# A 256 KB load moved from ScalarE's DMA queue to SyncE's, behind the loads already queued there

## The chip, the core and the metric

The kernel runs on one core of a Trainium2 chip. The metric is device time in microseconds (us), from one launch. PE is TensorE, ACT is ScalarE, DVE is VectorE, POOL is GpSimd, SP is SyncE, which in this kernel does nothing but wait on semaphores and issue DMAs. ACT can issue DMAs too, between its own instructions. Both queues are served in the order in which their engine issues, and the kernel's order on every engine is written out by hand.

## What is computed

Two graph layers with layer norm in front and a residual around each, on x of (8, 2048, 128) and an adjacency of (2048, 2048):

```python
h = jnp.maximum(_layernorm(x, axis=-1), 0.0)
x = x + relu(einsum('nm,bmo->bno', eye - d_inv_sqrt * relu((A + A.T) / 2) * d_inv_sqrt, h @ W0))
h = jnp.maximum(_layernorm(x, axis=-1), 0.0)
x = x + diag(adj) @ (h @ W1[0]) + triu(adj, 1) @ (h @ W1[1]) + tril(adj, -1) @ (h @ W1[2]) + bias
```

## The kernel before

The batch of 8 is cut into two halves of 4 (`HB`), and a tile of one half is 128 nodes by 4 x 128 features, 128x512 in fp32 (256 KB). There are 16 node blocks (`NB`). After an opening stage (row sums, first half's layer norm) come 64 steps c = 0 to 63, each one row block of a 2048-wide product: steps 0 to 15 are layer 0 on the first half, 16 to 31 layer 0 on the second half, 32 to 63 layer 1. Each value is held as a high and a low part, so a product is three matmuls (L490 to L492); a step has 16 blocks k of them, in four quarters q.

Only steps 0 to 15 matter for the change, since they do more than multiply. Beside the product of step c they build the symmetric adjacency strip of step c+1: SP loads a quarter of rows (`R`, L234) and a quarter of columns (`C`, L241), PE transposes the rows (L392), ACT copies them out (L540), DVE adds them to the columns (L712), ACT makes the high part `Lh` (L550) and at once issues the store of the sum to `s_dram` (L552), DVE makes the low part `Ll` (L718). The next load into the same quarter of `C` waits for that store (`st_s[q]`).

They also prepare the second half of the batch, one 256 KB tile `xp` a step. In step c: DVE takes the statistics of `xp` (L695, `np_st`), POOL the inverse root (L910), DVE the negative mean (L705), ACT normalises in place (L620), PE transposes it into `psZ` (L423, `turn(xp, yT)`, after block k = 11), ACT copies the high part `yTh` out (L640), DVE the low part (L859), and in the next step PE multiplies by W0. There is one `xp` buffer, so the tile of step c+1 can be loaded once the transpose of step c is done (semaphore `yT`). That load is the one that the change moves. `psZ` is shared with the transposed tile of the first half: `turn(xp, yT)` also waits for `hTh` (L627) and `hTl` (L849) having been read out of it.

SP's order in step c: R and C of strip c+1, quarter 3; the store of `AT` to `at_dram` (L274, 1088 KB); R and C of strip c+2, quarter 0; R and C of quarter 1; `xe` (L286, 256 KB); R and C of quarter 2. Waits come ahead of each: R for `rT` (the transposes of the rows that it overwrites), C for `llo` and `st_s[q]`, `at_dram` for `mk_ok`, `xe` for `x1_ok`. A wait that isn't met holds everything behind it.

The DVE takes the statistics at the start of its step, right after the last quarter's sum, and it too runs its list in order.

Of the kernel before, what the change touches and what calls it, by code (L numbers as in the profile page):

```python
# [14 lines left out]
NB = N // P  # L15
# [25 lines left out]
def wait(eng, sem, value):  # L41

    if isinstance(value, int) and value <= 0:
        return
    eng.wait_ge(sem, value)
# [24 lines left out]
def build(nc, x, adj, w_l0, w_l1, bias, out):  # L70
# [6 lines left out]
    xv = x.rearrange("(h b) (n p) f -> h n p b f", b=HB, p=P)  # L77
# [5 lines left out]
    with ctx:  # L83
        def sb(name, shape, dt=F32, at=ctx):
            return at.enter_context(nc.sbuf_tensor(name, shape, dt))

        def sems(*names):
            return [ctx.enter_context(nc.semaphore(n)) for n in names]
# [26 lines left out]
        with ExitStack() as layer0:  # L115
# [14 lines left out]
        xp = sb("xp", [P, W])  # L130
# [27 lines left out]
        ld_w, ld_diag, ld_bias, ld_xe, ld_xp, st_g, ld_g2, ld_lx = sems(  # L158
            "ld_w", "ld_diag", "ld_bias", "ld_xe", "ld_xp", "st_g", "ld_g2", "ld_lx")
# [11 lines left out]
        yT, yThi, yTlo, yw_ok = sems("yT", "yThi", "yTlo", "yw_ok")  # L171
# [24 lines left out]
        def blocks(ap):  # L196
            return ap.rearrange("p (b f) -> p b f", f=F)
# [6 lines left out]
        def step_wait(eng, sem, value):  # L204

            eng.wait_ge(const0, 1)
            wait(eng, sem, value)
# [5 lines left out]
        def _(sp):  # L213
# [50 lines left out]
            def body(t):  # L264
                c = t.c
                p = c % 2
                nxt = Step(t.i, c + 1)
                if c > L1:
                    store_out(t)
                if c < LAST - 1:  # L270
                    load_next(nxt, NQ - 1)
                if c < NB:
                    step_wait(sp, mk_ok, t.of(1, 1))
                    sp.dma_start(strip(at_dram, t, 0), AT[:, p, :]).then_inc(st_at[p], 16)  # L274
                for q in range(1, NQ):
                    if c < LAST - 2:
                        load_next(Step(t.i, c + 2), q - 1)
                    if q == 1 and c >= L1 + 2:
                        load_t(t)
                    if q == 2 and c < L1:  # L280
                        step_wait(sp, x1_ok, t.of(1, 0))
                        if c < NB:
                            src = xv[0, bass.ds(t.of(1, 0), 1)]
                        else:
                            src = xv[1, bass.ds(t.of(1, -NB), 1)]
                        sp.dma_start(blocks(xe[:, :]), src.rearrange("o p b f -> (o p) b f")).then_inc(ld_xe, 16)  # L286
                    if q == 2 and L1 <= c < LAST - 1:
                        step_wait(sp, lxl_ok, t.of(1, 1 - L1))
                        load_lx(nxt)
                        step_wait(sp, g2l_ok, t.of(1, 1 - L1))  # L290
                        load_g2(nxt)
                    if q == 3 and NB - 1 <= c < L1 + NB - 1:

                        if c == NB - 1:
                            sp.wait_ge(yT, NB)
                        else:
                            step_wait(sp, gpre_lo, t.of(1, 1 - NB))

                        if c >= L1 + 2:
                            sp.wait_ge(st_g, 16 * L1)  # L300
                        sp.dma_start(xp[:, :], strip(g_dram, t, NB - 1)[:, 0:W]).then_inc(ld_xp, 16)
                if L1 <= c < L1 + 2:
                    load_t(t)
                if c == L1 - 1:
                    load_lx(nxt)
                    load_g2(nxt)
# [17 lines left out]
            def store_out(t):  # L324

                step_wait(sp, o_ok, t.of(1, -L1))
                if t.c <= L1 + NB:
                    dst = ov[0, bass.ds(t.of(1, -L1 - 1), 1)]
                else:
                    dst = ov[1, bass.ds(t.of(1, -L1 - NB - 1), 1)]  # L330
                pp = (t.c - 1) % 2
                sp.dma_start(dst.rearrange("o p b f -> (o p) b f"), blocks(x1[:, pp, :])).then_inc(st_o[pp], 16)

            run_steps(sp, body)
            store_out(Step(None, LAST))
            for p in range(2):
# [173 lines left out]
        def _(act):  # L510
# [77 lines left out]
            def body(t):  # L588
                c = t.c
                pe_ = (c - 1) % 2  # L590
                nxt = Step(t.i, c + 1)
                if c:
                    split_hi(t, NQ - 1)
                if c >= L1:
                    wait(act, ld_lx, t.of(16, 16 * (1 - L1)))
                    wait(act, acc1, t.of(1, -L1))
                    A(lxh[:, :], lx[:, :], ACT.Copy).then_inc(lxh_ok, 1)
                    wait(act, ld_g2, t.of(16, 16 * (1 - L1)))
                    wait(act, slot_hi, t.of(1, -L1))
                    A(g2h[:, :], g2[:, :], ACT.Copy).then_inc(g2h_ok, 1)  # L600
                if c < NB - 1:
                    copy_T(nxt, 0)
                if c < LAST - 1:
                    split_hi(nxt, 0)
                if 1 <= c <= L1:
                    wait(act, z_ok, t.of(1, 0))
                    if c >= 3:
                        wait(act, st_t[pe_], t.pair(-1, 16))
                    elif c == 1:
                        act.wait_ge(wlo_ok, 1)  # L610
                    A(x1[:, pe_, :], z[:, :], ACT.Relu, scale=cur_e[:, 2:3]).then_inc(r1_ok, 1)
                if 1 <= c <= NB:
                    wait(act, yw_ok, t.of(1, 0))
                    A(Yh[:, bass.ds(t.of(1, -1), 1), :], psW[:, :].rearrange("p (o w) -> p o w", o=1), ACT.Copy,
                      scale=cur_e[:, 0:1]).then_inc(prep_hi, 1)
                if c < NB:
                    wait(act, p_nm, t.of(1, 1))
                    for b in range(HB):
                        f = slice(b * F, (b + 1) * F)
                        last = A(xp[:, f], xp[:, f], ACT.Relu, bias=npn.nm[:, b:b + 1], scale=npn.rs[:, b:b + 1])  # L620
                    last.then_inc(p_h, 1)
                elif c < L1 + NB:
                    prep(t)
                if 2 <= c < L1 + 2:
                    wait(act, hT, t.of(1, -1))
                    wait(act, g_ok, t.of(4, -8))
                    A(hTh[:, :], psZ[:, :], ACT.Copy).then_inc(hThi, 1)  # L627
                if c < NB - 1:
                    copy_T(nxt, 1)
                if c < LAST - 1:  # L630
                    split_hi(nxt, 1)
                if c < NB - 1:
                    copy_T(nxt, 2)
                if c < NB:
                    wait(act, yT, t.of(1, 1))
                    wait(act, yw_ok, t.of(1, 0))
                    if c < NB - 1:
                        act.dma_start(blocks(xp[:, :]), xv[1, bass.ds(t.of(1, 1), 1)]
                                      .rearrange("o p b f -> (o p) b f")).then_inc(ld_xp, 16)
                    A(yTh[:, :], psZ[:, :], ACT.Copy).then_inc(yThi, 1)  # L640
                if 2 <= c < L1 + 2:
                    gev_out(t, 0)
                    gev_out(t, 1)
                if c < LAST - 1:
                    split_hi(nxt, 2)
                if 1 <= c <= L1:
                    wait(act, e_nm, t.of(1, 0))
                    wait(act, hT, t.of(1, -1))
                    for b in range(HB):
                        f = slice(b * F, (b + 1) * F)  # L650
                        last = A(h2[:, f], x1[:, pe_, f], ACT.Relu, bias=ne.nm[:, b:b + 1], scale=ne.rs[:, b:b + 1])  # L651
                    last.then_inc(h2_ok, 1)
                if 2 <= c < L1 + 2:
                    gev_out(t, 2)
                    gev_out(t, 3)
                if c >= L1:
                    slot(t)
                if c < NB - 1:
                    copy_T(nxt, 3)
                if 2 <= c < L1 + 2:  # L660
                    wait(act, tev, t.of(4, -8 + 4))
                    act.dma_start(strip(t_dram, t, 2), x1[:, c % 2, :]).then_inc(st_t[c % 2], 16)
                    wait(act, gev, t.of(4, -8 + 4))
                    act.dma_start(strip(g_dram, t, 2), g12[:, :, :].rearrange("p k w -> p (k w)")).then_inc(st_g, 16)
# [352 lines left out]
```

## Time and profile before

| | us |
|---|---|
| median of three runs | 995.62 (994.29 to 997.95) |
| profiled execution, its time | 995.62 |
| profiled execution, its span | 993.9 |
| PE busy | 940.1 (95%) |
| DVE busy | 570.6 (57%) |
| ACT busy | 501.3 (50%) |
| POOL busy | 289.3 (29%) |

The span runs from the first to the last instruction of the profiled execution; 1.7 us of its time lie outside it. Busy time leaves out waiting and the issuing of DMAs. An engine with a q behind it (SPq, ACTq) is its sequencer: the instruction that issues a DMA. "Landed" is the time from the issue of a DMA to its last semaphore event.

### The profile page before, as it was taken

How to read it: one execution, taken by the hardware profiler on the slowest of the kernel's cores; microseconds unless marked ns; L12 is line 12 of the kernel's file. 1: busy time of each engine (PE TensorE's matmuls, PEld its weight loads, DVE VectorE, ACT ScalarE, POOL GpSimd, SP SyncE). 2: the span in 40 equal slices, each digit the busy share in tenths (PEclk: the TensorE clock that was granted, in tenths of full speed). 3: DMA queues.
4: the chain of work that ended last, by engine and by line, in shares of the span. 5: the costliest groups of instructions: out<-in, count | busy, mean ns of one | idle time of the engine just before them, and what ended most of it. 6: DMA issues, size and time to landing. Idle time of an engine off the chain costs nothing.

```text
span 993.9 us, 17630 instructions
## 1 busy us (share of the span) xinstructions
PE 940.1 (95%) x4614; PEld 790.7 (80%) x4614; DVE 570.6 (57%) x1491; ACT 501.3 (50%) x1058; POOL 289.3 (29%) x289
## 2 busy tenths in 40 slices
PE   4787799999999999999999999999999999999998
PEld 4776688878878788888888887788888888888886
DVE  5996777667677676656666655453333433334342
ACT  5986566666656665445454554443343433333331
POOL 4776143433434334344443442111111100000000
PEclk9877899999999999999999999999999999999999
DMA  8995689889998987556565555675666655555552
GB/s 234 320 331 158 200 286 309 306 294 299 306 320 287 310 302 237 173 153 171 171 190 169 171 158 181 181 222 182 187 188 187 193 169 160 170 162 168 168 156 75
DMA packets 181210, 213.73 MB, mean 215 GB/s; under 512 B 13616, under 2 KB 116016, under 8 KB 178992
## 3 DMA queue, kind: packets, MB, share of 16 engines
q1 hardware_dynamic: 154816, 167.36, 55.8%
q10 hardware_dynamic: 26352, 45.88, 12.9%
q8 instruction: 18, 0.29, 0.1%
q14 instruction: 24, 0.20, 0.1%
HBM read 145.04 MB, written 68.16 MB: 215 GB/s over the span
## 4 chain that ended last, share of the span: by engine, by line
PE 84%; issue 5%; ACT 3%; POOL 3%; DVE 2%; DMA 1%; ACTq 1%; SPq 0%; DVEq 0%; POOLq 0%
PE psAcc L490 21%; PE psAcc L492 21%; PE psAcc L491 21%; PE psG L461 3%; PE psA L392 3%; PE psG L463 2%; PE psG L462 2%; PE psZ L423 2%; POOL colacc L918 2%; PE psA L404 1%; ACT yTh L640 1%; PE psW L364 1%; POOL n_rs L910 1%; PE psW L363 1%; PE psAcc L504 1%
## 5 line engine op out<-in xcount | busy, mean ns | idle before, releaser
L550 ACT ACTIVATE Lh<-C 128x512 fp32r<-128x512 f32 x256 | 161.4, 631 | 286.3 <-PE psAcc L492 236.2
L490 PE MATMUL psAcc<-Xh,Lh 128*128 128x512 f32 x512 | 208.0, 406 | 5.4 <-DVE Xl L777 4.7
L492 PE MATMUL psAcc<-Xh,Ll 128*128 128x512 f32 x512 | 201.9, 394 | 0.0
L491 PE MATMUL psAcc<-Xl,Lh 128*128 128x512 f32 x512 | 201.5, 394 | 0.0
L490 PE MATMUL psAcc<-Yh,Lh 128*128 128x512 f32 x512 | 200.9, 392 | 0.0
L492 PE MATMUL psAcc<-Yh,Ll 128*128 128x512 f32 x512 | 200.3, 391 | 0.0
L491 PE MATMUL psAcc<-Yl,Lh 128*128 128x512 f32 x512 | 200.0, 391 | 0.0
L721 DVE TENSOR_TENSOR Ll<-C,Lh 128x512 fp32r<-128x512 f32 x128 | 90.8, 711 | 143.6 <-ACT Lh L550 143.5
L490 PEld LDWEIGHTS psAcc<-Xh,Lh 128*128 128x128 f32 x512 | 97.7, 191 | 23.7 <-issue 6.3
L492 PEld LDWEIGHTS psAcc<-Xh,Ll 128*128 128x128 f32 x512 | 97.1, 190 | 21.3
L492 PEld LDWEIGHTS psAcc<-Yh,Ll 128*128 128x128 f32 x512 | 96.1, 188 | 20.2
L491 PEld LDWEIGHTS psAcc<-Xl,Lh 128*128 128x128 f32 x512 | 97.8, 191 | 17.8
L491 PEld LDWEIGHTS psAcc<-Yl,Lh 128*128 128x128 f32 x512 | 96.2, 188 | 18.9
L490 PEld LDWEIGHTS psAcc<-Yh,Lh 128*128 128x128 f32 x512 | 96.2, 188 | 18.7
L718 DVE SCALAR_TENSOR_TENSOR Ll<-C,Lh 128x512 fp32r<-128x512 f32 x128 | 95.9, 749 | 22.2 <-ACT Lh L550 19.6
L585 ACT ACTIVATE g<-psG 128x256 f32<-128x256 f32 x128 | 43.0, 377 | 68.4 <-DVE x L797 67.6
L976 POOL TENSOR_TENSOR x<-x,biasb 128x512 f32<-128x512 f32 x32 | 44.1, 1379 | 99.6 <-ACT h L651 99.6
L970 POOL TENSOR_TENSOR Yl<-xp,Yh 128x512 f32 (+1 forms) x16 | 20.7, 1292 | 162.6 <-ACT Yh L674 162.6
L910 POOL TENSOR_TENSOR ne_rs<-ne_ve,mhalf 128x4 f32<-128x4 f32 x32 | 44.8, 1400 | 75.5 <-DVE ne_ve L702 75.5
L797 DVE SCALAR_TENSOR_TENSOR x<-psG,cur_g,x 128x128 f32<-128x128 f32 x128 | 42.1, 347 | 40.0 <-PE psG L463 39.6
L712 DVE TENSOR_TENSOR C<-AT,C 128x512 f32<-128x512 f32 x64 | 46.9, 733 | 22.3 <-ACT AT L540 22.3
L540 ACT ACTIVATE AT<-psA 128x512 f32<-128x512 f32 x64 | 37.6, 590 | 43.2 <-PE psA L392 43.2
(124 smaller groups left out, 1469.8 us busy)
## 6 DMA issues: line engine op xcount, KB each, us to landing
C<-at_dram SPq DMA_DIRECT2D x128, 256.0 KB, 2.7
at_dram<-AT SPq DMA_DIRECT2D x16, 1088.0 KB, 5.5
R<-in_adj SPq DMA_DIRECT2D x64, 256.0 KB, 6.4
C<-in_adj SPq DMA_DIRECT2D x64, 256.0 KB, 4.8
s_dram<-C ACTq DMA_DIRECT2D x64, 256.0 KB, 4.3
g_dram<-g ACTq DMA_DIRECT2D x32, 512.0 KB, 4.2
C<-s_dram SPq DMA_DIRECT2D x64, 256.0 KB, 3.7
xe<-in_x SPq DMA_DIRECT2D x32, 256.0 KB, 3.7
```

What stands on the lines that cost most here:

```text
L490: mm(acc, lh, rh[:, k, :], start=k == 0, stop=False)
L491: mm(acc, lh, rl[:, k, :], start=False, stop=False)
L492: mm(acc, ll, rh[:, k, :], start=False, stop=c < L1 and k == NB - 1).then_inc(used, 1)
L540: A(AT[:, s.c % 2, q * Q:(q + 1) * Q], psA[:, q % 2, :], ACT.Copy).then_inc(at_ok, 1)
L550: A(Lh[:, q, :], C[:, q, :], ACT.Relu if s.c < L1 else ACT.Copy).then_inc(lhi, 1)
L585: A(g12[:, :, b * F:(b + 1) * F], psG[:, b % 2, F:3 * F].rearrange("p (k f) -> p k f", k=2), ACT.Copy).then_inc(gev, 1)
L712: V.tensor_tensor(C[:, q, :], AT[:, s.c % 2, q * Q:(q + 1) * Q], C[:, q, :], ALU.add).then_inc(S_ok, 1)
L718: V.scalar_tensor_tensor(out=Ll[:, q, :], in0=C[:, q, :], scalar=0.0, in1=Lh[:, q, :].bitcast(F32), op0=ALU.max, op1=ALU.subtract).then_in ...
L721: V.tensor_tensor(Ll[:, q, :], C[:, q, :], Lh[:, q, :].bitcast(F32), ALU.subtract).then_inc(llo, 1)
L797: V.scalar_tensor_tensor(out=x1[:, t.c % 2, f], in0=psG[:, b % 2, 0:F], scalar=cur_g[:, 3:4], in1=x1[:, t.c % 2, f], op0=ALU.mult, op1=ALU ...
L910: return G.tensor_tensor(out=out, in0=base, in1=exponent, op=ALU.pow)
L976: G.tensor_tensor(out=blocks(x1[:, pe_, :]), in0=blocks(x1[:, pe_, :]), in1=biasb[:, :].unsqueeze(1).to_broadcast([P, HB, F]), op=ALU.add) ...
```

## The change

The 15 loads of `xp` from `x` (tile of step c+1, in step c, for c = 0 to 14) are no longer issued by ACT ahead of its copy of `yTh`, but by SP, behind the `xe` load and ahead of R and C of strip c+2, quarter 2. SP waits for `yT` itself. The first load of `xp` (L260) was on SP already. Nothing else is altered.

```diff
                         sp.dma_start(blocks(xe[:, :]), src.rearrange("o p b f -> (o p) b f")).then_inc(ld_xe, 16)
+                    if q == 2 and c < NB - 1:
+
+                        step_wait(sp, yT, t.of(1, 1))
+                        sp.dma_start(blocks(xp[:, :]), xv[1, bass.ds(t.of(1, 1), 1)]
+                                     .rearrange("o p b f -> (o p) b f")).then_inc(ld_xp, 16)
                     if q == 2 and L1 <= c < LAST - 1:
...
                 if c < NB:
                     wait(act, yT, t.of(1, 1))
                     wait(act, yw_ok, t.of(1, 0))
-                    if c < NB - 1:
-                        act.dma_start(blocks(xp[:, :]), xv[1, bass.ds(t.of(1, 1), 1)]
-                                      .rearrange("o p b f -> (o p) b f")).then_inc(ld_xp, 16)
                     A(yTh[:, :], psZ[:, :], ACT.Copy).then_inc(yThi, 1)
```

On SP, in step 1 of the program, this stood in a row before:

```order
L234 DMA R<-in_adj 128x512 [waits rT,const0]
L241 DMA C<-in_adj 128x4x128 [waits const0,st_s1,llo]
L286 DMA xe<-in_x 128x4x128 [waits x1_ok,const0]
L234 DMA R<-in_adj 128x512 [waits rT,const0]
L241 DMA C<-in_adj 128x4x128 [waits const0,st_s2,llo]
```

and this stands there now:

```order
L234 DMA R<-in_adj 128x512 [waits rT,const0]
L241 DMA C<-in_adj 128x4x128 [waits const0,st_s1,llo]
L286 DMA xe<-in_x 128x4x128 [waits x1_ok,const0]
L290 DMA xp<-in_x 128x4x128 [waits yT,const0]
L234 DMA R<-in_adj 128x512 [waits rT,const0]
L241 DMA C<-in_adj 128x4x128 [waits const0,st_s2,llo]
```

The `xp` load has come in behind the C load that waits for `st_s1`, and takes the place that the R load of quarter 2 had.

On ACT, in the body of the first loop (L45 and the ISA rows are register arithmetic and waits), this stood before:

```order
L540 ACTIVATE AT<-psA 128x512 [waits rT]
L638 ISA [waits yw_ok,yT]
L638 DMA xp<-in_x 128x4x128
L640 ACTIVATE yTh<-psZ 128x512
L45 REGISTER_ALU
```

and this stands there now:

```order
L545 ACTIVATE AT<-psA 128x512 [waits rT]
L642 ACTIVATE yTh<-psZ 128x512 [waits yw_ok,yT]
L45 REGISTER_ALU
```

The copy of `yTh` carries the two waits itself, and follows the copy of `AT` directly.

## Rows read from the trace of the kernel before

**Rows 1.** Busy time by stretch: steps 0 to 15, and the rest
```profile
core 0: us, PE busy (x) PEld busy (x) DVE busy (x) ACT busy (x) POOL busy (x), PEclk, DMA share, GB/s
119.00:383.00 264.00, 253.67 (x1390) 213.88 (x1390) 189.40 (x563) 162.95 (x343) 102.42 (x133) 1.00 0.88 297
383.00:993.90 610.90, 602.99 (x2730) 502.40 (x2728) 292.19 (x663) 251.85 (x503) 119.04 (x84) 1.00 0.57 173
```

**Rows 2.** Timeline near 258 us, all engines: start, us, engine, instruction, [idle before]
```profile
254.54 0.58 ACT L627 ACTIVATE hTh<-psZ 128x512 fp32r<-128x512 f32 x1
255.02 0.59 ACT L540 ACTIVATE AT<-psA 128x512 f32<-128x512 f32 x1
...
258.15 0.60 ACT L540 ACTIVATE AT<-psA 128x512 f32<-128x512 f32 x1 [0.96 <-PE psA L392]
258.35 0.42 ACTq L638 DMA_DIRECT2D xp<-in_x  x1
258.81 0.60 ACT L640 ACTIVATE yTh<-psZ 128x512 fp32r<-128x512 f32 x1
...
260.94 0.44 PE L461 MATMUL psG<-Wh,hTh 128*128 128x384 f32 x1 [0.75 <-ACT g L585]
```

**Rows 3.** Timeline of SP's issues in the same step, and one step on
```profile
256.88 0.74 SPq L234 DMA_DIRECT2D R<-in_adj  x1
263.00 0.38 SPq L241 DMA_DIRECT2D C<-in_adj  x1
...
264.26 0.35 SPq L234 DMA_DIRECT2D R<-in_adj  x1
...
283.17 0.45 SPq L234 DMA_DIRECT2D R<-in_adj  x1
```

**Rows 4.** What SP waited for, 144 to 380 us: total us, times, longest
```profile
SPq L45 <- DMA s_dram<-C: 107.9, 31, 6.9
```

**Rows 5.** Timeline of the following step: statistics of xp, its transpose, the store
```profile
265.45 0.86 DVE L695 BATCH_NORM_STATS2 np_st<-xp 128x6 f32<-128x128 f32 x4
...
274.41 0.63 PE L423 MATMUL psZ<-ident,xp 128*128 128x128 f32 x4
...
275.12 0.40 ACTq L552 DMA_DIRECT2D s_dram<-C  x1
```

**Rows 6.** The same three in step 2, where they follow each other closest
```profile
138.71 0.86 DVE L695 BATCH_NORM_STATS2 np_st<-xp 128x6 f32<-128x128 f32 x4
...
146.29 0.63 PE L423 MATMUL psZ<-ident,xp 128*128 128x128 f32 x4
...
146.78 0.34 ACTq L552 DMA_DIRECT2D s_dram<-C  x1
```

**Rows 7.** Issue to landing of the 15 moved loads (L638), us
```profile
DMA to landing us min/median/max: 3.7/5.8/6.9
```

**Rows 8.** The same of the 12 xe loads (L286) from 150 to 372 us
```profile
DMA to landing us min/median/max: 3.6/5.2/7.3
```

**Rows 9.** The same of the s_dram stores (L552) from 150 to 372 us
```profile
DMA to landing us min/median/max: 2.6/4.9/7.2
```

**Rows 10.** Timeline of ACT and SP in step 3: a store, and SP behind it
```profile
164.56 0.34 ACTq L552 DMA_DIRECT2D s_dram<-C  x1
...
171.24 0.46 SPq L234 DMA_DIRECT2D R<-in_adj  x1
```

**Rows 11.** Timeline of PE: the transposes of xp in steps 3 and 15
```profile
164.19 0.60 PE L423 MATMUL psZ<-ident,xp 128*128 128x128 f32 x4
...
383.10 0.60 PE L423 MATMUL psZ<-ident,xp 128*128 128x128 f32 x4
```

**Rows 12.** Timeline of SP in step 0, behind xe
```profile
119.38 0.45 SPq L234 DMA_DIRECT2D R<-in_adj  x1
```

**Rows 13.** Timeline of PE near 620 us: a wait, and matmuls behind it
```profile
620.05 0.41 PE L461 MATMUL psG<-Wh,hTh 128*128 128x384 f32 x1 [2.24 <-ACT hTh L627]
...
622.69 0.63 PE L490 MATMUL psAcc<-Xh,Lh 128*128 128x512 f32 x1
```

## The prediction

> **What bounds the kernel now.** I read the stretches first. Steps 0 to 15 take 264 us and PE is busy for 253.67 of them; the rest takes 610.90 us with PE busy for 602.99 [rows 1]. So PE bounds the kernel throughout, there is no slack behind step 15 that could take up a delay, and whatever the change does in steps 0 to 15 reaches the end in full. The same rows say that in steps 0 to 15 the DMA engines are busy for 0.88 of the time, against 0.57 later: a transfer there queues, and the moment of its issue matters.
>
> Next the timeline of one step in the middle (the one whose transpose of `xp` comes just before 258 us, and the next, whose transpose is at 274.41 [rows 5]; the steps around look the same). I look for three things: what the removed issue holds up, where SP stands when the load would be issued, and how long the load may be late.
>
> **What leaves ACT.** ACT issues the `xp` load at 258.35, for 0.42 us, and the copy of `yTh` starts at 258.81, 0.66 behind the start of the copy ahead of it; two such copies with no issue between them start 0.48 apart (254.54 and 255.02) [rows 2]. The issue overlaps the copy that is running, so what is saved is 0.66 - 0.48 = 0.18 us, not 0.42. It isn't hidden: DVE's `yTl`, its two `x` updates and ACT's `g` follow, and PE's matmul at 260.94 waited 0.75 us for that `g` [rows 2]. If nothing else changed, 15 steps x 0.18 = 2.7 us would be gained at most. That is the whole gain, and it needs PE to be what sets the pace.
>
> **What SP gets.** The wait for `yT` costs nothing by itself: next in SP's list stands an R load that waits for transposes which PE does after `turn(xp, yT)`. Nothing behind the new wait becomes later through it. What counts is what stands ahead. SP issues an R load at 256.88 and then nothing until the C load at 263.00; the `xe` load and the next R load (264.26) follow [rows 3]. That hole is the wait for the store of `C`, quarter 1, to land; such waits are SP's largest, 107.9 us in 31 times [rows 4]. The `xp` load now takes the place of the R load, so it is issued at 264.26 instead of 258.35 [rows 2, 3]: **5.9 us later**. The issue itself also puts 0.4 to 0.6 us on SP ahead of R and C of quarter 2. Those are loads for the step after next, and in the stretch PE and DVE wait for none of them, so I cost that at nothing; if they were just in time it would be 15 x 0.6 = 9 us, within the upper end.
>
> **How late that is.** The statistics of the next tile start at 265.45 [rows 5]. At present the load is issued 7.1 us ahead of them and takes 5.8 us in the median [rows 7]: 1.3 us in hand. On SP it stands behind C and `xe`; its nearest rows are the `xe` loads, same size, same source, issued one place ahead, median 5.2 us, 3.6 to 7.3 [rows 8]. I take 5.2; its own former 5.8 is above it, and is kept for the range. So it lands at 264.3 + 5.2 = 269.5, and DVE, which runs its list in order, waits about 4 us where it waited for nothing.
>
> DVE's delay doesn't reach PE whole. From the statistics to the transpose there are 8.96 us in this step (265.45 to 274.41) [rows 5], but in step 2, where these pieces follow each other without a pause, 7.6 us (138.71 to 146.29) [rows 6]. The path is statistics, `Ll`, the sum of quarter 0, then ACT's `Lh`, `x`, `Yh`, the four normalisations of `xp`, `hTh`, and DVE's `hTl`, for which `turn(xp, yT)` waits because of `psZ`. So 1.35 us are absorbed and PE is 4.0 - 1.35 = 2.7 us late in the first such step.
>
> **It closes a loop.** This isn't a delay that is paid once. Behind the transpose's partner `hTl` DVE makes the sum of quarter 1, ACT stores it, and SP's C load, and so the next `xp` load, waits for that store. Round the loop:
> - `xp` issue to landing: 5.2 us [rows 8];
> - landing (statistics start at once) to transpose: 7.6 us [rows 6];
> - transpose to the issue of the store of quarter 1: 0.5 us (146.29 to 146.78) [rows 6];
> - issue of that store to the place of the `xp` load on SP: D. It is 8.05 us in one step (275.12 to 283.17) [rows 3, 5] and 6.7 in another (164.56 to 171.24) [rows 10]; the steps from 4 to 13 lie between.
>
> The sum is 13.3 + D. D is the unknown cost. In the profile the store is slow because SP has just queued the 1088 KB of `at_dram` and three more loads ahead of it. Now it is issued some 2.5 us later while those go out as before, so it finds less in front: I take the short end, 6.7. Then **a step takes 20.0 us**. With 8.05 it is 21.35. At the other end, the fastest store in the stretch landed in 2.6 us [rows 9], and from landing to the place on SP it is about 1.6, so D = 4.2 and the loop would be 17.5, below today's pace; the load would then cost nothing in steady state. The median store, 4.9 [rows 9], gives D = 6.5 and 19.8, near what I take.
>
> Today's pace from step 3 to 15 is (383.10 - 164.19) / 12 = 18.24 us [rows 11]. Twelve steps at 20.0 add 12 x 1.76 = **21 us**. Steps 1 to 3 I walk from SP's place in step 0, 119.38 [rows 12]: transpose at 119.4 + 5.2 + 7.6 = 132.2, store at 132.7, `xp` issue at 139.4, transpose 152.2, next issue 159.4, transpose 172.2. That one is at 164.19 now [rows 11], so it is 8 us late; since little is queued so early I take **7 us**. The 0.18 us on ACT lies off the loop (the copy of `yTh` isn't in it) and counts nothing. Sum: 21 + 7 = 28 us on the profiled 995.62 us (span 993.9), which is the median itself: 1023.6, said as **1024 us**.
>
> A rule of the Trainium skill speaks against this: by "DMA: Bandwidth & Descriptors", section "Issuing engines are not separate DMA queues", DMAs from different engines run on the same 16 DMA engines and interleave, and the choice of engine only saves sequencer time. By that alone the move would be worth the 2.7 us at most. The trace doesn't contradict it; the move here costs through SP's wait ahead of the issue, before any DMA engine is asked.
>
> **Rivals.**
> - *No change, or a little faster (0.08).* This holds if the load is in time from SP. It decides at the place of the `xp` load: issued by 265.45 - 5.2 = 260.2 it would cost nothing, against 264.26 in rows 3; or if SP's C load is released early because the store of quarter 1 lands some 4 us sooner. What speaks for it: the `xp` load no longer shares the DMA engines with that store. Against it: the store is issued before the load today and lands ahead of it. The time would be 995.62 - 2.7 = 993 to 996.
> - *Paid once (0.12).* The store in its later place lands so fast (D up to 5) that the loop comes out at 18.3 or less and only the first steps are late: +5 to +10, 1001 to 1006.
> - *The loop as forecast (0.70).* D from 5.7 to 8.05 gives 19.0 to 21.35 us a step: 12 x 0.8 + 6 = +15 to 12 x 3.1 + 8 = +45.
> - *More (0.10).* The `xp` load now lies in front of R, C and the 768 KB of ACT's `t_dram` and `g_dram` stores, all in one burst. If it takes 6.9 us, the slowest of rows 7, in place of 5.2, each step costs 1.7 more, +24. PE's clock can add to it: a wait of 2.24 us was followed by a 128x512 matmul of 0.63 us where 0.39 is usual, that is 1.2 for 2.4 GHz granted [rows 13]. PE's waits in the forecast are about that long. Most of such a loss would fall in time in which PE has slack anyway, since PE isn't in the loop. About 1045 to 1055.
>
> That the move doesn't take place isn't a case: the order of both queues is fixed by the program.
>
> **How the numbers follow.** The likeliest case gives 1024. The forecast's own range is 1010 (D = 5.7, 6 us for the start) to 1041 (D = 8.05). With the 0.12 of the case paid once and 0.10 of the slow one beside it, the range goes down to 1004, into the upper part of the former, and up to 1043; outside are the neutral case and parts of these two, about 2 in 10. About 0.5%, 5 us, is what a measurement of this kernel tells from no change. Faster by more: 0.02, since 2.7 us is the whole gain. Within: 0.06. Slower: 0.92.
>
> **What would show it.** In the profile after: SP issues `xp` behind `xe`, 1.2 to 1.3 us behind C; DVE has a new wait ahead of `np_st` for the DMA of `xp`, 15 times, 1.5 to 3 us each; transposes of `xp` are about 20 us apart; SP still waits for `s_dram` ahead of C. PE's idle time shows up in front of `turn(xp, yT)`, released by `hTl`, while its wait for `g` shrinks from 0.75 to about 0.6. Steps 16 to 63 take the same 610 us. The prediction is wrong if DVE doesn't wait ahead of `np_st`, or if it waits and PE's step stays near 18.3.

## The result and the profile after

| | before | after |
|---|---|---|
| median, us | 995.9 (994.29 to 997.95) | 1023.22 (1016.56 to 1025.05) |
| ratio, with its 95% interval | | 1.0252 (1.0209 to 1.0294) |
| span of the profiled execution | 993.9 | 1021.1 |
| PE busy | 940.1 (95%) | 947.7 (93%) |
| DVE busy | 570.6 | 570.4 |
| ACT busy | 501.3 | 499.8 |

The medians are of four executions each. The move makes the kernel 2.5% slower. The work of DVE and ACT is the same. Of the 27.2 us of span that have come in, PE is busy for 7.6, 5.9 of them in steps 0 to 15 (see the clock below), and idle for the rest. Two medians further down hold a slow execution that the ratio beside them leaves out: 1021.57 us beside 1002.02 to 1005.83 for the late load on ScalarE's queue, and 1022.72 us beside 1004.87 to 1014.52 for `xp` ahead of `xe`. The line numbers of the kernel after are 5 higher for PE and for ACT ahead of the place of the load, and 2 higher for ACT behind it, for DVE and for POOL.

The stretches of the kernel after, columns as in [rows 1]:

```profile
119.00:410.00 291.00, 259.56 (x1386) 219.05 (x1384) 189.11 (x559) 160.79 (x342) 101.35 (x133) 0.97 0.82 271
410.00:1021.10 611.10, 602.36 (x2728) 502.67 (x2728) 293.85 (x665) 252.15 (x505) 118.77 (x84) 1.00 0.57 172
```

All of it lies in steps 0 to 15: 291.0 us in place of 264.0. The 48 steps behind them take 611.1 us and took 610.9. The DMA engines' share has fallen from 0.88 to 0.82: the same bytes over a longer time, so this isn't bandwidth that has run out.

The chain that ended last, by engine and by line (the page's fourth part):

```profile
PE 62%; DMA 12%; issue 7%; ACT 6%; DVE 5%; POOL 5%; SPq 1%; ACTq 1%; DVEq 0%; POOLq 0%
PE psAcc L495 17%; PE psAcc L497 17%; PE psAcc L496 17%; DMA xp<-in_x 6%; DMA s_dram<-C 5%; POOL colacc L920 3%; ACT xp L625 2%; DVE C L714 2%; PE psG L466 2%; PE psG L468 2%; PE psG L467 2%; POOL n_rs L912 1%; PE psZ L428 1%; DVE np_st L69
```

The moved load and the `s_dram` store now stand on it, with 6% and 5% of the span. They alternate on it: this is the loop.

One turn of it, in the timelines of ACT, SP, DVE and PE:

```profile
269.76 0.41 PE L428 MATMUL psZ<-ident,xp 128*128 128x128 f32 x2 [1.38 <-DVE hTl L851]
...
270.47 0.34 ACTq L557 DMA_DIRECT2D s_dram<-C  x1
...
276.44 0.38 SPq L241 DMA_DIRECT2D C<-in_adj  x1
277.06 0.38 SPq L286 DMA_DIRECT2D xe<-in_x  x1
277.69 0.37 SPq L290 DMA_DIRECT2D xp<-in_x  x1
278.32 0.47 SPq L234 DMA_DIRECT2D R<-in_adj  x1
...
283.30 0.87 DVE L697 BATCH_NORM_STATS2 np_st<-xp 128x6 f32<-128x128 f32 x4 [4.19 <-DMA xp<-in_x]
...
290.96 0.85 PE L428 MATMUL psZ<-ident,xp 128*128 128x128 f32 x4 [3.09 <-DVE hTl L851]
```

From one transpose of `xp` to the next it is 0.71 us to the store's issue, 7.22 to the issue of `xp` (D), 5.61 until the statistics start, 7.66 to the transpose: 21.2. SP waits as in [rows 3], and `xp` stands where the R load stood.

The waits of the kernel after, DVE's from 110 to 410 us and PE's from 144 to 410 (us in total, times, longest):

```profile
DVE np_st L697 <- DMA xp<-in_x: 38.9, 12, 4.5
```
```profile
PE psZ L428 <- DVE hTl L851: 23.7, 10, 4.3
PE psG L466 <- ACT g L590: 5.6, 10, 0.6
```

The first line is new. The 23.7 us are what of it reaches PE, with 2.85 us more ahead of the transpose of step 15, shown below. The last was 0.75 us a time [rows 2]: ACT's copy of `yTh` is no longer held up.

The transposes of `xp` in steps 3 and 15, to be held against [rows 11]:

```profile
169.10 0.60 PE L428 MATMUL psZ<-ident,xp 128*128 128x128 f32 x4
...
410.89 1.08 PE L428 MATMUL psZ<-ident,xp 128*128 128x128 f32 x4 [2.85 <-DVE hTl L851]
```

Step 3 is 4.9 us late (164.19 before). The next twelve steps take (410.89 - 169.10) / 12 = 20.15 us each, against 18.24: 22.9 us more. With 0.6 us less behind step 15 that is 27.2, the whole difference of the spans.

The store of the turn above also waits once it is issued. From 270.8 to 273.6 us only SP's queue, q1, has packets; ACT's, q10, has none, though the store was issued on it at 270.47. The queues' part of the profile for this stretch (packets, MB, share of the 16 engines):

```profile
q1 hardware_dynamic: 422, 0.63, 90.2%
```

### The profile page after: what moved, and what is told of

It reads as the page before. It is cut to its first block, busy times and chain, and to the rows that moved or that the text cites. A ratio compares the mean times of both kernels' runs of the same rounds, so it can differ in the third digit from the quotient of the medians.

```text
span 1021.1 us, 17643 instructions
## 1 busy us (share of the span) xinstructions
PE 947.7 (93%) x4614; PEld 798.9 (78%) x4614; DVE 570.4 (56%) x1491; ACT 499.8 (49%) x1058; POOL 288.0 (28%) x289
## 4 chain that ended last, share of the span: by engine, by line
PE 62%; DMA 12%; issue 7%; ACT 6%; DVE 5%; POOL 5%; SPq 1%; ACTq 1%; DVEq 0%; POOLq 0%
PE psAcc L495 17%; PE psAcc L497 17%; PE psAcc L496 17%; DMA xp<-in_x 6%; DMA s_dram<-C 5%; POOL colacc L920 3%; ACT xp L625 2%; DVE C L714 2%; PE psG L466 2%; PE psG L468 2%; PE psG L467 2%; POOL n_rs L912 1%; PE psZ L428 1%; DVE np_st L697 1%; ACT Yh L619 1%
## 5 line engine op out<-in xcount | busy, mean ns | idle before, releaser
L893 DVE TENSOR_TENSOR x<-psAcc,x 128x512 f32<-128x512 f32 x32 | 22.1, 692 | 59.0 <-PE psAcc L509 46.6
## 6 DMA issues: line engine op xcount, KB each, us to landing
C<-at_dram SPq DMA_DIRECT2D x128, 256.0 KB, 2.7
R<-in_adj SPq DMA_DIRECT2D x64, 256.0 KB, 5.9
C<-in_adj SPq DMA_DIRECT2D x64, 256.0 KB, 3.7
s_dram<-C ACTq DMA_DIRECT2D x64, 256.0 KB, 3.8
C<-s_dram SPq DMA_DIRECT2D x64, 256.0 KB, 3.7
xe<-in_x SPq DMA_DIRECT2D x32, 256.0 KB, 3.6
```

## The experiments

Below, "a step" is the mean of the twelve between those two transposes, taken from each run's own trace. "Turn" is the transpose of `xp`, or the stretch from one such transpose to the next. These traces are of one execution each, not always one near the median.

### On SyncE's queue, but ahead of the store's wait

`between` is called in `load_next` behind the R load and ahead of the waits for `llo` and `st_s[q]`; here it waits for `yT` and loads `xp`. The diff is against the kernel after.

```diff
-                        load_next(Step(t.i, c + 2), q - 1)
+                        load_next(Step(t.i, c + 2), q - 1, (lambda: load_xp(t)) if q == 2 and c < NB - 1 else None)
...
-                    if q == 2 and c < NB - 1:
-
-                        step_wait(sp, yT, t.of(1, 1))
-                        sp.dma_start(blocks(xp[:, :]), xv[1, bass.ds(t.of(1, 1), 1)]
-                                     .rearrange("o p b f -> (o p) b f")).then_inc(ld_xp, 16)
```

> The moved load stays on SyncE's queue, but stands between the R load and the C load of quarter 1, so ahead of the wait for the s_dram store. Theory (the place behind that wait costs, not the queue): it is issued at about 257.5 in a step whose transpose is at 256.0, lands ahead of the statistics, DVE doesn't wait for it, steps 3 to 15 stay at 18.2 us, and ScalarE's copy of yTh starts 0.18 us earlier in some 13 steps: 993 to 994 us, 0.997 to 0.998 of the kernel before. Rival (another DMA on SyncE costs by itself, by 0.6 us of issuing or by what it pushes back): some 9 us more than before, 1005.

993.97 us, ratio 0.9983 (0.9973 to 0.9993); a step is 18.05 us. SP's and DVE's timelines, about a transpose at 260.74:

```profile
261.47 0.76 SPq L234 DMA_DIRECT2D R<-in_adj  x1
262.48 0.76 SPq L312 DMA_DIRECT2D xp<-in_x  x1
```
```profile
270.02 0.86 DVE L699 BATCH_NORM_STATS2 np_st<-xp 128x6 f32<-128x128 f32 x4
```

The load goes out 1.7 us behind the turn and DVE doesn't wait for it (in the whole run 3 times, 5.6 us, all near the start). Same queue, same bytes, ahead of C and `xe`: no loss in the median. The queue isn't the cause, the place in it is. The rival's 9 us didn't come. The first steps are an exception in this trace, which is of the slowest of eleven executions (997.3 us): the transpose of step 3 comes at 169.93 us, 5.7 later than before, and the next twelve steps give 2.3 us back.

### On ScalarE's queue, but late

Against the kernel before:

```diff
-                    if c < NB - 1:
-                        act.dma_start(blocks(xp[:, :]), xv[1, bass.ds(t.of(1, 1), 1)]
-                                      .rearrange("o p b f -> (o p) b f")).then_inc(ld_xp, 16)
                     A(yTh[:, :], psZ[:, :], ACT.Copy).then_inc(yThi, 1)
...
                     gev_out(t, 2)
                     gev_out(t, 3)
+                if c < NB - 1:
+                    act.dma_start(blocks(xp[:, :]), xv[1, bass.ds(t.of(1, 1), 1)]
+                                  .rearrange("o p b f -> (o p) b f")).then_inc(ld_xp, 16)
```

> The load stays on ScalarE's queue, but is issued behind its last copy of g in the step, near the place in time where SyncE issues it after the change. Theory (lateness alone costs, through a loop): place 7.4 us behind the transpose of xp, landing 5.2, statistics to transpose 7.7 give a loop of 20.3 us, 2.1 more than 18.24 in twelve steps and some 4 us for the first ones: 1020 to 1030 us. Here the loop doesn't hold the s_dram store. Rival (the cost lies in SyncE's queue, in the store's wait or in what is pushed back there): no change, 996.

1004.43 us, ratio 1.0085 (1.0067 to 1.0103); a step is 19.02 us. It is slower, so lateness alone costs, on either queue; but by 8 to 9 us, not by 25 to 35. Its terms, from the timelines of PE, ACT and DVE:

```profile
259.19 0.63 PE L423 MATMUL psZ<-ident,xp 128*128 128x128 f32 x4 [0.74 <-DVE hTl L849]
...
265.87 0.42 ACTq L654 DMA_DIRECT2D xp<-in_x  x1
...
269.61 0.87 DVE L695 BATCH_NORM_STATS2 np_st<-xp 128x6 f32<-128x128 f32 x4 [1.03 <-DMA xp<-in_x]
...
277.45 0.63 PE L423 MATMUL psZ<-ident,xp 128*128 128x128 f32 x4
```

The issue comes 6.6 us behind the turn in the mean, not 7.4, and 4.7 us later the statistics start, not 5.2 (the load lands in 4.5 us in the median, 3.7 to 6.5); 7.7 us on comes the transpose: 6.6 + 4.7 + 7.7 = 19.0. The way of reckoning holds, two of its inputs were too large. The load now goes out ahead of SP's C and `xe`; that this is why it lands sooner isn't tested. Against the kernel after, this loop goes through PE, ACT and the load and leaves the store out: that is 1.1 us a step.

### On ScalarE's queue, one place later

Against the kernel before:

```diff
-                    if c < NB - 1:
-                        act.dma_start(blocks(xp[:, :]), xv[1, bass.ds(t.of(1, 1), 1)]
-                                      .rearrange("o p b f -> (o p) b f")).then_inc(ld_xp, 16)
                     A(yTh[:, :], psZ[:, :], ACT.Copy).then_inc(yThi, 1)
+                    if c < NB - 1:
+                        act.dma_start(blocks(xp[:, :]), xv[1, bass.ds(t.of(1, 1), 1)]
+                                      .rearrange("o p b f -> (o p) b f")).then_inc(ld_xp, 16)
```

> The load stays on ScalarE's queue and is issued one place later, behind the copy of yTh and not ahead of it. Theory (the issue held the copy up by 0.18 us in the steps where PE waits for g, and the load has 1.3 us in hand): 993 to 994 us. Rival (the issue is hidden behind the copy ahead of it, or what it holds up is only moved): 996. If the 0.6 us later issue were to meet the statistics, DVE would wait and the time would be above 996.

991.7 us, ratio 0.9961 (0.9949 to 0.9974): the fastest kernel of this study, and a little faster than the 993 to 994 expected. A step is 18.10 us. Compare the timeline of ACT and PE with [rows 2]:

```profile
258.08 0.60 ACT L540 ACTIVATE AT<-psA 128x512 f32<-128x512 f32 x1 [0.96 <-PE psA L392]
258.30 0.42 ACTq L639 DMA_DIRECT2D xp<-in_x  x1
258.58 0.59 ACT L637 ACTIVATE yTh<-psZ 128x512 fp32r<-128x512 f32 x1
...
260.70 0.44 PE L461 MATMUL psG<-Wh,hTh 128*128 128x384 f32 x1 [0.58 <-ACT g L585]
```

The copies are 0.50 us apart in place of 0.66, and PE waits 0.58 for `g` in place of 0.75. The load isn't later at all: its issue starts 0.22 us behind the start of the copy of `AT` (0.20 before), even before the copy of `yTh` that stands ahead of it in the program. So the saving that the change aimed at was to be had where the load stood. In this trace the twelve steps give 12 x 0.14 = 1.7 us; the median is 3.6 us lower, with an interval from 2.6 to 5.1, and what lies between I can't place.

### The kernel after, at_dram beside the store

This and all that follow but the last are made from the kernel after. `store_at` holds the two lines that are taken out.

```diff
-                if c < NB:
-                    step_wait(sp, mk_ok, t.of(1, 1))
-                    sp.dma_start(strip(at_dram, t, 0), AT[:, p, :]).then_inc(st_at[p], 16)
...
-                        load_next(Step(t.i, c + 2), q - 1)
+                        load_next(Step(t.i, c + 2), q - 1, (lambda: store_at(t)) if q == 2 and c < NB else None)
```

> The kernel after, with the 1088 KB store of AT to at_dram moved from the head of SyncE's step to just ahead of the C load of quarter 1 (behind R, C of quarter 0 and R of quarter 1). Theory (the s_dram store is slow because at_dram lies in front of it): the time from the issue of that store to the issue of the xp load falls from 6.5 to 4.5 to 5, while xp itself takes up to 1 us longer behind at_dram: 18.7 to 19.3 us a step, 1005 to 1013 us. Rival (the DMA engines' total work sets it, whatever the order): 1020 to 1025.

1043.55 us, ratio 1.0485 (1.047 to 1.0501); a step is 21.27 us. Both expectations failed. The timelines of SP and ACT:

```profile
280.96 0.35 SPq L234 DMA_DIRECT2D R<-in_adj  x1
281.57 0.37 SPq L314 DMA_DIRECT2D at_dram<-AT  x1
288.75 0.39 SPq L243 DMA_DIRECT2D C<-in_adj  x1
...
290.00 0.37 SPq L289 DMA_DIRECT2D xp<-in_x  x1
```
```profile
281.64 0.35 ACTq L560 DMA_DIRECT2D s_dram<-C  x1
```

`at_dram` is issued 0.07 us ahead of the store here, so it was still in front of it, and fresh: D is 8.36 us, 7.5 in the mean. I had taken the order in SP's list for the order against ACT's store. Whether `at_dram`'s bytes matter, or their place, the kernels with a 256 KB `at_dram` and with an earlier one take up.

### The kernel after, with less to load

```diff
-                        sp.dma_start(blocks(xp[:, :]), xv[1, bass.ds(t.of(1, 1), 1)]
-                                     .rearrange("o p b f -> (o p) b f")).then_inc(ld_xp, 16)
+                        sp.dma_start(blocks(xp[:, :])[:, 0:1, :], xv[1, bass.ds(t.of(1, 1), 1)]
+                                     .rearrange("o p b f -> (o p) b f")[:, 0:1, :]).then_inc(ld_xp, 16)
```

> The kernel after, with the moved load cut to one of its four blocks of 128 features, 64 KB in place of 256 KB (the other three blocks of the second half's input aren't loaded, so that part is computed from stale data). Theory (the landing time of this load is a term of the loop, in full): it lands in 3 to 4 us in place of 5.2, so a step takes 18.4 to 19 us in place of 20.15 and the time is 1000 to 1010. Rival (SyncE's place and its waits set the pace, not the landing): 1020 to 1023.

1012.87 us, ratio 1.0156 (1.0131 to 1.0181); a step is 19.41 us. Issue to landing of this load, and of the 256 KB load of the kernel after:

```profile
DMA to landing us min/median/max: 3.4/4.1/5.0
```
```profile
DMA to landing us min/median/max: 4.2/4.9/6.5
```

A step is 0.74 us shorter. The medians differ by about as much, 0.8 us, but that is a coincidence, as the means over the twelve turns show: issue to landing is 4.17 us in place of 5.22, from the issue to the statistics it is 1.25 us less, and D is 0.55 us more, 6.75 in place of 6.20. So the landing is a term of the loop, and part of what it gives is taken back by another term: the store now comes 3.7 us behind `at_dram` in place of 4.15, and lands in 5.3 us in place of 4.8. The size of the saving was wrong: a quarter of the bytes lands only a sixth sooner in the median, a fifth in the mean.

### The kernel after, with a 256 KB at_dram

```diff
-                    sp.dma_start(strip(at_dram, t, 0), AT[:, p, :]).then_inc(st_at[p], 16)
+                    sp.dma_start(strip(at_dram, t, 0)[:, 0:Q], AT[:, p, 0:Q]).then_inc(st_at[p], 16)
```

> The kernel after, with the store of AT to at_dram cut from 1088 to 256 KB (the adjacency of the second layer is then wrong: every quarter is read from the first). Theory (the s_dram store of quarter 1 lands late because at_dram's 1088 KB share the DMA engines with it): from its issue to the xp issue 4 to 5 us in place of 6.2, a step 18.3 to 19 us, 1000 to 1010. Rival, which moving at_dram right beside that store has left open (the store takes 5 to 6 us because of the R and C loads, and at_dram doesn't matter): 1018 to 1023.

1007.03 us, ratio 1.0093 (1.0064 to 1.0123); a step is 18.64 us. D in the same place (266.87 to 271.65) is 4.78, the mean over the twelve steps 5.1, where it is 6.2 in the kernel after; the store lands in 3.7 us in the mean and not in 4.8, with `at_dram` as far ahead of it (4.1 us) and the same loads between. So a good part of the store's time goes with the bytes of `at_dram`. Whether their place counts as well is still open here.

### The kernel after, xp ahead of xe

```diff
+                    if q == 2 and c < NB - 1:
+
+                        step_wait(sp, yT, t.of(1, 1))
+                        sp.dma_start(blocks(xp[:, :]), xv[1, bass.ds(t.of(1, 1), 1)]
+                                     .rearrange("o p b f -> (o p) b f")).then_inc(ld_xp, 16)
                     if q == 2 and c < L1:
                         step_wait(sp, x1_ok, t.of(1, 0))
...
-                    if q == 2 and c < NB - 1:
-
-                        step_wait(sp, yT, t.of(1, 1))
-                        sp.dma_start(blocks(xp[:, :]), xv[1, bass.ds(t.of(1, 1), 1)]
-                                     .rearrange("o p b f -> (o p) b f")).then_inc(ld_xp, 16)
```

> The kernel after, with the xp load ahead of the xe load and not behind it, so still behind the C load that waits for the s_dram store. Theory (the loop's terms add): 0.6 us earlier in each turn of the loop, 19.5 us a step in place of 20.15, some 8 us less in all: 1012 to 1018. Rival (the pace is set by another wait, by the DMA engines' load or by the throttled clock): 1020 to 1025.

1012.77 us, ratio 1.0135 (1.0086 to 1.0184). That is within what the sum of the terms says, but the single times run from 1004.87 to 1022.72, further apart than most here, and the profiled execution is the slowest of them (a step is 19.68 us in it, where 19.5 was expected). So I take from it only that 0.6 us on the loop is worth about 10 us, within several.

### The kernel after, without the store of quarter 1

```diff
-                if 1 <= s.c <= NB:
+                if 1 <= s.c <= NB and q != 1:
                     step_wait(sp, st_s[q], s.of(16, 0))
...
-                if s.c < NB:
+                if s.c < NB and q != 1:
                     act.dma_start(strip(s_dram, s, 0, q), C[:, q, :]).then_inc(st_s[q], 16)
```

> The kernel after, without the s_dram store of quarter 1 in steps 0 to 15 and without SyncE's wait for it (the second half of the batch then reads quarter 0 of the stored adjacency twice, so it is wrong). Theory (the wait for that store, ahead of the xp issue, is what makes the load late): the C load goes as soon as the low part of quarter 1 is made, some 2.5 us behind the transpose, and xp 1.3 us behind that, at about 260.0 where the limit is 260.2: 994 to 1000 us. Rival (SyncE would be late all the same, by its other waits or issues): 1010 or more.

998.92 us, ratio 1.0020 (1.0002 to 1.0038); a step is 18.06 us. In SP's timeline, about a transpose at 262.15, and in DVE's waits from 110 to 420 us:

```profile
265.08 0.38 SPq L241 DMA_DIRECT2D C<-in_adj  x1
265.70 0.38 SPq L286 DMA_DIRECT2D xe<-in_x  x1
266.33 0.37 SPq L290 DMA_DIRECT2D xp<-in_x  x1
```
```profile
DVE np_st L697 <- DMA xp<-in_x: 4.0, 2, 3.3
```

The order on SP is that of the kernel after; the C load goes 2.9 us behind the turn and `xp` 4.2. Without the store and the wait for it the loss is gone, but for the first steps. The store's 256 KB are gone as well, and this run doesn't tell the two apart; but the kernel with `xp` on SP ahead of that wait keeps every byte and has no loss in the median either.

### The kernel after, at_dram 6 us earlier

```diff
                 if c < LAST - 1:
-                    load_next(nxt, NQ - 1)
-                if c < NB:
-                    step_wait(sp, mk_ok, t.of(1, 1))
-                    sp.dma_start(strip(at_dram, t, 0), AT[:, p, :]).then_inc(st_at[p], 16)
+                    load_next(nxt, NQ - 1, (lambda: store_at(t)) if c < NB else None)
```

So the store of `AT` stands behind R of quarter 3 and ahead of the wait for `st_s[3]`.

> The kernel after, with the store of AT to at_dram issued ahead of the C load of quarter 3 and not behind it, so some 6 us earlier, at the end of one burst of loads and not at the head of the next; same bytes, same queue. Theory (what counts is that at_dram's bytes lie in front of the s_dram store of quarter 1; the run with at_dram issued right beside that store kept it in front): D, from the issue of that store to the xp issue, 4.5 to 5.2 us in place of 6.2, about as with the 256 KB at_dram, a step 18.6 to 19.2 us, 1004 to 1013. Rival (the bytes count wherever they lie, since the DMA engines are busy for 0.82 of the time): 1018 to 1024.

999.69 us, ratio 1.0040 (1.0016 to 1.0063); a step is 18.15 us. More than I expected: nothing is left out, no byte is saved, and 23 of the 27 us are back. SP's and ACT's timelines, about a transpose at 260.99:

```profile
254.17 0.35 SPq L234 DMA_DIRECT2D R<-in_adj  x1
254.77 0.37 SPq L314 DMA_DIRECT2D at_dram<-AT  x1
...
264.51 0.38 SPq L243 DMA_DIRECT2D C<-in_adj  x1
265.13 0.38 SPq L285 DMA_DIRECT2D xe<-in_x  x1
265.76 0.37 SPq L289 DMA_DIRECT2D xp<-in_x  x1
```
```profile
261.70 0.34 ACTq L560 DMA_DIRECT2D s_dram<-C  x1
```

`at_dram` goes out 6.9 us ahead of the store, not 3.1 as in the kernel after (267.39 and 270.47 there), and D is 4.06. The DMA engines are busy for 0.90 of steps 0 to 15 here, more than in either kernel. So it isn't their load, it is what lies in front of the store.

More than `at_dram` has moved, though. SP's timeline between the lines above:

```profile
255.91 0.39 SPq L243 DMA_DIRECT2D C<-in_adj  x1
256.56 1.40 SPq L234 DMA_DIRECT2D R<-in_adj  x1
262.53 0.38 SPq L243 DMA_DIRECT2D C<-in_adj  x1
263.19 0.37 SPq L234 DMA_DIRECT2D R<-in_adj  x1
```

C of quarter 0 and R of quarter 1 go out behind the store here; in the kernel after they stand in front of it, at 268.83 and 270.00. C of quarter 0 waited for the store of quarter 0, which had `at_dram` in front this time (issued at 256.33, 1.6 us behind it, landed at 262.27). So SP issues nothing in the 5.1 us ahead of the store of quarter 1, which lands in 2.59 us. How much of that is due to `at_dram` and how much to the 512 KB of the two loads, this run doesn't tell apart; the kernel with the 256 KB `at_dram` shows that its bytes count by themselves.

### Both good edits

The load on ScalarE's queue behind the copy of `yTh`, as in the third kernel, and `at_dram` as in the last one. The diff of the two together, against the kernel before:

```diff
-                    load_next(nxt, NQ - 1)
+                    load_next(nxt, NQ - 1, (lambda: store_at(t)) if c < NB else None)
...
                     A(yTh[:, :], psZ[:, :], ACT.Copy).then_inc(yThi, 1)
+                    if c < NB - 1:
+                        act.dma_start(blocks(xp[:, :]), xv[1, bass.ds(t.of(1, 1), 1)]
+                                      .rearrange("o p b f -> (o p) b f")).then_inc(ld_xp, 16)
```

> The load of xp on ScalarE's queue behind the copy of yTh, and at_dram issued ahead of the C load of quarter 3. Theory (steps 3 to 15 are bound by PE at 18.2 us in both, and the xp load was in time already, so an earlier landing of the stores gives nothing more): the same as with the first edit alone, 991 to 993 us. Rival (the earlier at_dram frees SyncE enough to shorten the first steps or to take away more waits of PE): 988 to 990. If at_dram now meets the xp load or holds back C of quarter 3: 994 or more.

992.99 us, ratio 0.9981 (0.9971 to 0.9992); a step is 18.10 us, as with the first edit alone. That is no better than the first edit alone, as the theory has it: where the load is in time, PE sets the pace, and an earlier store has nothing to give.

## Why the prediction was right, and where it wasn't

Forecast 1024 us with 1004 to 1043; measured 1023.22. The terms:

| | forecast, us | trace after, us |
|---|---|---|
| xp issue to landing, mean of steps 4 to 15 | 5.2 | 5.2 |
| statistics to transpose, where they follow closely | 7.6 | 7.7 |
| transpose to the store's issue | 0.5 | 0.7 |
| D, mean | 6.7 | 6.2 |
| a step | 20.0 | 20.15 |
| steps 3 to 15 | +21 | +22.9 |
| up to step 3 | +7 | +4.9 |

The four terms measured add to 19.8; the other 0.35 us come from the turns in which the load was in time, where the statistics start later than it lands and the transpose comes later than 7.7 us behind them. That the total is within 1 us of the forecast is luck in part: 1.9 us too little for steps 3 to 15 and 2.1 too much for the first steps cancel.

- **The place on SP.** Right: 1.25 us behind C, 0.63 behind `xe`. The kernel that keeps the queue and gives the load another place shows that this is the cause.
- **The loop.** Right, and the experiments take hold of its terms: a smaller load shortens the step by 0.74 us, a smaller `at_dram` by 1.5, and without the store and its wait the step is back at 18.06. What the forecast didn't have is that the terms hang together: what one of them loses brings the store nearer to `at_dram`, and D grows, by 0.55 us with the small load. The kernel with the late load on ScalarE's queue shows that a loop without SP exists too, 1.1 us shorter.
- **D.** It is the step that was wrong in part. I took 6.7 since the store would find less in front, and so it does: in the mean `at_dram` goes out 4.15 us ahead of it and it lands in 4.8 us, where the kernel before has 2.4 and 6.0. But D isn't one value. In ten of the twelve turns it is 6.1 to 7.2, in the other two 4.1 to 4.2. In SP's and ACT's timelines of the kernel after, in the turn behind the one shown above, one of these:

```profile
286.27 0.37 SPq L274 DMA_DIRECT2D at_dram<-AT  x1
286.90 0.35 SPq L234 DMA_DIRECT2D R<-in_adj  x1
292.09 0.38 SPq L241 DMA_DIRECT2D C<-in_adj  x1
...
295.82 0.37 SPq L290 DMA_DIRECT2D xp<-in_x  x1
```
```profile
286.32 0.35 ACTq L557 DMA_DIRECT2D s_dram<-C  x1
...
291.67 0.34 ACTq L557 DMA_DIRECT2D s_dram<-C  x1
```

  Here the delay has pushed the store of quarter 0 (286.32) behind `at_dram`, by 0.05 us; in the turn before, it went out at 265.10, 2.3 us ahead of it, and landed in 2.5 us. Now it takes 5.6, until 291.93, and C of quarter 0 waits for it (SP's waits, 287.3 to 292.2 us):

```profile
SPq L241 <- DMA s_dram<-C: 4.3, 1, 4.3
```

  So that C and the R behind it go out only after the store of quarter 1 at 291.67, which has nothing in front but the `at_dram` of 5.4 us earlier and an R: it lands in 2.69 us, D is 4.15, and the next load of `xp` (issued at 295.82) is in time. The other turn of the two, and step 2, go the same way. So 20.15 is a mean over turns of 19.0 to 21.4 us. That the steps from 4 on would be alike was the assumption that failed; it cost little. The support that I gave for 6.7 was wrong too: the 4.9 us of [rows 9] is the median over the stores of all four quarters. Those of quarter 1 in steps 3 to 14 took 5.2 to 6.6 us, 6.0 in the mean, which gives 7.6 for D today and not 6.5.
- **The waits.** "15 times, 1.5 to 3 us each" was wrong: 12 times, 3.2 us each in the mean. The three turns without a wait belong to the same point. The length contradicted my own sum, in which a step of 20.0 us has 1.76 + 1.35 = 3.1 us of waiting.
- **The first steps.** Mis-sized, 7 for 4.9 us. The store of step 2 landed in 2.6 us, with D = 3.7 (149.99 to 153.65), where I had walked with 6.7.
- **ScalarE.** 0.18 us a step, off the loop: right, PE's wait for `g` fell to 0.6. That it can be had by moving the issue behind the copy, I hadn't seen; I had taken the saving as tied to the issue's leaving.
- **The rivals.** *Paid once* is nearly what the kernel would have been with another place for `at_dram` (999.7) or without the store (998.9), so its condition was named rightly, and it didn't hold. *No change* needed the issue by 260.2 in a step with the transpose at 256.0, so 4.2 us behind it. Without the store it comes 4.2 behind and is in time; late on ScalarE, at 6.7, it isn't.
- **The clock.** It is granted at 0.97 in steps 0 to 15, where it was 1.00 [rows 1]; behind PE's wait of 3.09 us its 128x384 matmuls took 0.67 us, where 0.34 is usual. The step with that stretch is 19.74 us long, below the mean. PE's busy time in steps 0 to 15 grows by 5.9 us, and I read it as lying in time in which PE had slack; no run here tests that by itself.

By the Trainium skill, "DMA: Bandwidth & Descriptors", section "Issuing engines are not separate DMA queues", the choice of engine saves only the sequencer's time. Where the load is early the runs agree within 2.3 us: 993.97 on SP, 991.7 on ScalarE. Late they differ, 1004.43 on ScalarE and 1023.22 on SP, through the wait that SP meets ahead of the issue: it costs 27 us, ten times the saving.

## What to carry to other kernels

A DMA that is moved to another engine's queue takes on every wait that stands ahead of it there. Read from the timeline when that engine reaches the place, not how busy it is, and compare with when the data is wanted less the landing time; then see whether the late use delays what the place itself waits for, since such a loss is paid in every step. If an issue only holds up the instruction behind it, swap the two first. If a store's landing gates a queue, look at what large transfers were issued just before it on either queue, and give them another place. And don't add up the terms of such a loop as if each stood alone: a shorter one moves the next against everything else in the step.

## What the runs showed of the hardware that I hadn't expected

- A DMA issue that stands behind an activation in the program went out 0.28 us before that activation started, while the one ahead of it was running; ahead of it, the same issue delayed the activation's start by 0.16 us.
- A load of 64 KB took 4.1 us to land where one of 256 KB took 4.9, in the same place of the same queue.
- A 256 KB store on one queue took 5.8 us to land with 1088 KB and 768 KB issued on the other in the 3.1 us before it, and 2.6 us with nothing issued there in the 5.1 us before it, while the DMA engines were busier (0.90 of steps 0 to 15 against 0.82). With the 1088 KB cut to 256 KB and the rest in front it took 3.3 us in one turn, 3.7 in the mean.
- For at least 2.8 of the 5.8 us none of the store's bytes moved: the profile has packets of the other queue alone.
